# Partition-order spread of keys and queries, key buffer cleared in the feed-forward stage, last batch summed in its residual rows, pads by SyncE

## The edit

- Keys and queries are written to `spread` with the partition as the outer dimension, and the key buffer's order of heads changes with it. For the first batch ScalarE issues the stores and loads of the queries.
- GpSimd clears the key buffer in two parts between the scatters of the first feed-forward stage, where VectorE and GpSimd cleared it after the stage. `mid` is read before the attention weights are loaded, and some waits for these move later.
- The last batch takes its residual from `xb`, the rows it was normalised from, biased during its units; its statistics are taken tile by tile. The scatter of the batch before comes after the last accumulation, and the sums are copied to `stage` beside the routing.
- SyncE writes the pad rows with plain DMAs at a start read from `pad_pos`, where GpSimd scattered them.

```diff
-        spread = nc.dram_tensor("spread", [2, 2, 2 * HD, NQ, DC * S], F16, kind="Internal").ap()
+        spread = nc.dram_tensor("spread", [2, 2, NQ, 2 * HD, DC * S], F16, kind="Internal").ap()
-        km16 = big[:, 0:H * S].bitcast(F16).rearrange("p (b h s) -> p b h s", b=2, h=H)
+        km16 = big[:, 0:H * S].bitcast(F16).rearrange("p (b q e m s) -> p b q e m s", b=2, q=NQ, e=2, m=DC)
...
 sync, ffn(n):
+                sp.wait_ge(pad_ready, n + 1)
+                for g in range(G):
+                    row = sp.value_load(pad_pos[0:1, g:g + 1], min_val=0, max_val=SPARE)
+                    sp.dma_start(sorted_rows[bass.ds(row, P), :], pads[:, g, :]).then_inc(pads_written, 16)
                 sp.wait_ge(tables_ready, n + 1)
...
-                sp.wait_ge(pads_scattered, 16 * G * (n + 1))
+                sp.wait_ge(pads_written, 16 * G * (n + 1))
...
 sync, spread_keys(b, par):
-                    sp.dma_start(spread[0, l].rearrange("r q n -> q r n"), kt[:, l]).then_inc(k_out, 16)
-                sp.wait_ge(q_ready, (b + 1) * DC)
-                for l in range(2):
-                    sp.dma_start(spread[1, l].rearrange("r q n -> q r n"), qt[:, l]).then_inc(q_out, 16)
+                    sp.dma_start(spread[0, l].rearrange("q r n -> (q r) n"), kt[:, l].rearrange("p c s -> p (c s)")).then_inc(k_out, 16)
+                if b:
+                    sp.wait_ge(q_ready, (b + 1) * DC)
+                    for l in range(2):
+                        sp.dma_start(spread[1, l].rearrange("q r n -> (q r) n"), qt[:, l].rearrange("p c s -> p (c s)")).then_inc(q_out, 16)
                 sp.wait_ge(k_out, (b + 1) * 32)
...
-                        sp.dma_start(km[par][r:r + HD, h::2, :],
-                                     spread[0, part_, HD * h:HD * (h + 1)].rearrange("i q (m s) -> i (q m) s", m=DC)).then_inc(km_loaded, 16)
+                        sp.dma_start(km[par][r:r + HD, :, h].rearrange("p q m s -> p q (m s)"),
+                                     spread[0, part_, :, HD * h:HD * (h + 1)].rearrange("q i n -> i q n")).then_inc(km_loaded, 16)
 sync, spread_queries(b, par):
-                    sp.dma_start(qs[par][r:r + 2 * HD], spread[1, part_].rearrange("r q (m s) -> r (q m) s", m=DC)).then_inc(qs_loaded, 16)
+                    sp.dma_start(qs[par][r:r + 2 * HD].rearrange("p (q m) s -> p q (m s)", q=NQ), spread[1, part_].rearrange("q r n -> r q n")).then_inc(qs_loaded, 16)
...
 sync, batch:
-                    load_batch(b + 2)
+                    load_batch(min(b + 2, B - 1))
...
-                if not first_:
+                if not first_ and not last:
                     sp.wait_ge(scattered[1], b * (16 * TB))
-                sp.dma_start(stage[:, :, 0:D], rows_of(b)).then_inc(res_loaded, 16)
+                if not last:
+                    sp.dma_start(stage[:, :, 0:D], rows_of(b)).then_inc(res_loaded, 16)
...
 sync, after ffn(0) (the five loads stood ahead of the wait for y_scattered):
+            sp.wait_ge(d_done, NS * E)
+            sp.wait_ge(w_saved, 16 * NGU)
             sp.wait_ge(y_scattered, 16 * NS)
             load_batch(0)
-            sp.wait_ge(apads_made, 3)
-            sp.wait_ge(km_zero, 1)
+            (loads of wv_s, wo_s, bo_s, bv_t, nbias)
+            sp.wait_ge(apads_made, 2)
+            sp.wait_ge(km_zero, 2)
+            sp.wait_ge(k_ready, DC)
+            spread_keys(0, 0)
             sp.wait_ge(xa_ready, (prep_use(0) + 1) * TB)
             load_batch(1)
-            sp.wait_ge(k_ready, DC)
-            spread_keys(0, 0)
-            spread_queries(0, 0)
             shift_values(0, 0)
...
 sync, after attention:
-            for g in range(G):
-                if g == G - 1:
+            for g in (2, 3, 0, 1):
+                if g == 3:
                     sp.wait_ge(res_ready, B * TB + OPEN)
+                if g == 0:
+                    sp.wait_ge(rows_ready, 1)
                 (reload of the saved weights of group g)
...
 gpsimd, ffn(0):
+                half = H * S // 2
+                low, high = -(-half // RW), -(-2 * half // RW)
+                with pool.Fori(0, low + 2) as j:
+                    put(j)
+                pool.memset(big[:, 0:half], 0.0).then_inc(km_zero, 1)
+                with pool.Fori(low + 2, high + 1) as j:
+                    put(j)
+                pool.memset(big[:, half:2 * half], 0.0).then_inc(km_zero, 1)
+                for j in range(high + 1, NS):
                     put(j)
...
-            pool.wait_ge(w_saved, 16 * NGU)
+            pool.wait_ge(qk_scaled, 2)
             pool.memset(va[0], 0.0).then_inc(apads_made, 1)
-            pool.memset(big[:, H * S // 2:H * S], 0.0).then_inc(apads_made, 1)
...
 gpsimd, side(s, b, par):
+                if s == "residual_next":              # unit 14 of the last batch
+                    bias_residual(b, xb, xb_loaded, B + 1)
...
 gpsimd, end of attention (the last batch's side steps no longer hold "scatter"):
             accumulate(B - 1, 1, NWIN - 2)
-            bias_residual(B - 1)
             accumulate(B - 1, 1, NWIN - 1)
-            power(route_use(B - 1), ln_t[:, 5, :], stage[:, :, C_RSTD], B + 1)
+            scatter_rows(B - 1)
+            power(route_use(B - 1), ln_t[:, 5, :], ln_t[:, 4, :], B + 1)
             scatter(2 * B - 1, route_use(B - 1), stage, B, scattered[1])
-            scatter_pads(1)
...
 scalar, before attention:
+            act.wait_ge(q_ready, DC)
+            for l in range(2):
+                act.dma_start(spread[1, l].rearrange("q r n -> (q r) n"), qt[:, l].rearrange("p c s -> p (c s)")).then_inc(q_out, 16)
+            act.wait_ge(apads_made, 2)
             for t in range(TB):
                 copy_v(0, 0, t)
+            act.wait_ge(q_out, 32)
+            for t, part_ in enumerate((0, 0, 1)):
+                r = 2 * HD * t
+                act.dma_start(qs[0][r:r + 2 * HD].rearrange("p (q m) s -> p q (m s)", q=NQ), spread[1, part_].rearrange("q r n -> r q n")).then_inc(qs_loaded, 16)
...
 tensor, before the first projection (both waits now stand ahead of the bias product):
-            pe.wait_ge(aw_loaded, 16 * ATTN_LOADS)
-            pe.wait_ge(apads_made, 3)
             pe.wait_ge(qk_scaled, 2)
...
 vector, tables(n, tot):
-                nc.vector.tensor_copy(pad_pos[:], padf[:])
+                nc.vector.tensor_copy(pad_pos[:], padf[:]).then_inc(pad_ready, 1)
 vector, after ffn(0):
-            nc.vector.memset(big[:, 0:H * S // 2], 0.0).then_inc(km_zero, 1)
 vector, end of attention:
-            for t in range(TB):
-                add_residual(B - 1, t)
-            dve.wait_ge(res_ready, B * TB + OPEN)
             dve.wait_ge(pos_ready, 2 * B - 1)
-            whole(stats_route(B + 1, stage, stage_i, (B - 1) * TB))
-            norm_route(route_use(B - 1), stage)
+            for t in range(TB + 1):
+                if t < TB:
+                    add_residual(B - 1, t, xb)
+                if t:
+                    dve.wait_ge(res_ready, (B - 1) * TB + t + OPEN)
+                    i = nc.vector.bn_stats(stats[:, t - 1, :], xb[:, t - 1, 0:D])
+            whole(norm_stats(B + 1, xb, mean_b[:], i))
+            normalise(route_use(B - 1), xb, mean_b[:], ln_t[:, 4, :])
+
+            dve.wait_ge(scattered[1], (B - 1) * 16 * TB)
+            nc.vector.tensor_copy(stage_i[:, :, C_TOK], token_no[:, (B - 1) * TB:B * TB])
+            nc.vector.tensor_copy(stage[:, :, C_MEAN], mean_b[:])
+            nc.vector.tensor_copy(stage[:, :, C_RSTD], ln_t[:, 4, :])
+            nc.vector.tensor_copy(stage[:, :, 0:D], xb).then_inc(rows_ready, 1)
```

More of the change, by code:

```diff
@@ L241, in macaron_kernel @@
         scattered = [sem("scattered1"), sem("scattered2")]
-        totals_done, table_step, tables_ready, pads_scattered = (sem("totals_done"), sem("table_step"),
-                                                                 sem("tables_ready"), sem("pads_scattered"))
+        totals_done, table_step, tables_ready, pads_written = (sem("totals_done"), sem("table_step"),
+                                                                 sem("tables_ready"), sem("pads_written"))
+        pad_ready = sem("pad_ready")
         xs_loaded, xn_ready, x_high, x_split, x_turned = (sem("xs_loaded"), sem("xn_ready"), sem("x_high"), sem("x_split"),
@@ L277, in macaron_kernel @@
         batch_open, unit_open, scatter_open = sem("batch_open"), sem("unit_open"), sem("scatter_open")
+        rows_ready = sem("rows_ready")
         def prep_use(b):
@@ L334, in macaron_kernel @@
         ROUTE_LAST = dict(residual=6, o0=8, o1=9, add0=9, o2=10, add1=10, r_stats0=10, o3=11, add2=11, r_stats1=11, add3=12,
-                          r_stats2=12, r_stats3=13, r_norm=13, r_norm0=15, r_norm1=16, turn_route0=17, copy_route0=17,
-                          turn_route1=17, copy_route1=17, logits0=18, logits1=18, logits2=19, logits3=19, exp_logits=19, pick0=20,
-                          pick1=21, choose0=21, choose1=22, rank=23, rank_base=24, place=24, scatter=24)
```

(74 more changed lines are left out.)

## What the kernel has to compute

```python
x = hidden_states                                   # [8, 512, 256] f32
x = x + 0.5 * ffn(layernorm(x))
x = x + attention(layernorm(x))
x = x + 0.5 * ffn(layernorm(x))

def ffn(x):          # 4 groups of 2 experts; a token goes to its best group
    mv, mi = normalised_top_k(sigmoid(x @ macro_w), 1)
    uv, ui = normalised_top_k(sigmoid(einsum('td,gde->tge', x, micro_w)), 2)
    w = group and expert weights of each token
    h = silu(x @ gate_w[e]) * (x @ up_w[e])          # 256 -> 512
    return sum over e of w[:, e] * (h @ down_w[e])   # 512 -> 256

def attention(x):    # 16 heads of 16; windows of 128 tokens at a stride of 64
    q, k, v = x @ Wq + bq, x @ Wk + bk, x @ Wv + bv
    for each window (the last one counts twice):
        p = softmax(q_win @ k_win.T / 4 + pos_bias)
        merged[window] += p @ v_win
    return (merged / counts) @ Wo + bo
```

## Where the time went without the edit

| | |
|---|---|
| Measured time, median of 3 runs | 1353.22 us (1348.62 to 1354.01) |
| Profiled execution, its own time | 1357.0 us |
| Its span | 1355.3 us |
| PE busy | 1094.5 us (81%) |
| DVE busy | 897.5 us (66%) |
| ACT busy | 670.0 us (49%) |
| POOL busy | 346.2 us (26%) |
| Chain that ended last | PE 63%, DVE 8%, issue 5%, POOL 4%, DMA 4%, ACT 4% |

### Its profile

How to read it: one execution, slowest core, us unless ns; L and a number is a source line. 1 busy time by engine, 2 the same in 40 slices (tenths; PEclk the granted TensorE clock), 3 DMA queues, 4 the chain that set the end, 5 groups by cost and what they waited for, 6 DMA issues and landing times.

```text
span 1355.3 us, 30430 instructions
## 1 busy us (share of the span) xinstructions
PE 1094.5 (81%) x7627; PEld 704.3 (52%) x7628; DVE 897.5 (66%) x3515; ACT 670.0 (49%) x2354; POOL 346.2 (26%) x576
## 2 busy tenths in 40 slices
PE   4423099999999349998999989898853699999995
PEld 3422045556656225566666566666533366566653
DVE  5688855555555529898888889888944455555551
ACT  1004433333333128988878888788840233333331
POOL 3411401111111402325352625343442011111111
PEclk9999999999999679898989899998975899999997
DMA  8810157776555341440413132322007355555562
GB/s 271 304 39 16 55 120 187 184 177 151 116 118 114 109 101 38 112 101 20 133 50 101 59 92 70 81 91 61 33 32 279 79 123 115 117 122 115 117 118 47
DMA packets 249940, 148.00 MB, mean 109 GB/s; under 512 B 194736, under 2 KB 228656, under 8 KB 249072
## 3 DMA queue, kind: packets, MB, share of 16 engines
q1 hardware_dynamic: 243024, 128.04, 38.5%
q0 software_dynamic: 6816, 18.81, 4.4%
HBM read 58.26 MB, written 36.36 MB: 70 GB/s over the span
## 4 chain that ended last, share of the span: by engine, by line
PE 63%; DVE 8%; issue 5%; POOL 4%; DMA 4%; ACT 4%; SPq 1%; DVEq 0%; POOLq 0%; ACTq 0%
PE bank L1005 25%; PE bank L1015 13%; PE bank L963 6%; PE bank L1080 5%; PE bank L1142 4%; ACT w_all L929 3%; PE bank L1115 3%; PE bank L1102 3%; DVE w_all L1592 2%; PE bank L1153 2%; PE bank L977 1%; DVE w_all L1611 1%; DVE xa L1285 1%; DVE w_all L1517 1%; POOL sorted_rows L608 1%
## 5 line engine op out<-in xcount | busy, mean ns | idle before, releaser
L1005 PE MATMUL bank<-w_all,ctxt 128*128 x1680 | 388.4, 382 | 47.4 <-DMA ctxt<-ctxt 45.8
L929 ACT ACTIVATE w_all<-w_all 128x128 f32<-128x128 f32 x896 | 348.2, 391 | 100.0 <-DVE w_all L1592 97.8
L1005 PEld LDWEIGHTS bank<-w_all,ctxt 128*128 128x128 f16 x1680 | 165.2, 98 | 222.2 <-issue 55.9
L1592 DVE CUSTOM_DVE_ANT_0 w_all<-bank,w_all 128x128 f32<-128x128 f32 x896 | 205.7, 286 | 71.5 <-PE bank L1115 65.1
L1426 DVE SCALAR_TENSOR_TENSOR hb<-bank,ew,sl 128x512 f32<-128x512 f32 x140 | 105.1, 751 | 192.1 <-ACT sl L824 191.8
L1015 PE MATMUL bank<-w_all,qs 128*128 x1680 | 208.1, 274 | 5.5 <-DVE yt L1445 3.6
L824 ACT ACTIVATE sl<-bank,back 128x512 f32<-128x512 f32 x140 | 96.2, 687 | 200.1 <-PE bank L1005 200.1
L1015 PEld LDWEIGHTS bank<-w_all,qs 128*128 128x128 f16 x1680 | 164.8, 98 | 55.3 <-issue 7.0
L929 ACT ACTIVATION_READ_ACCUMULATOR w_all<-w_all 128x1 f32 x896 | 168.5, 188 | 0.0
L1611 DVE COPY w_all<-bank 128x512 f32<-128x512 f32 x224 | 153.8, 687 | 2.2 <-PE bank L963 2.2
L963 PE MATMUL bank<-ident,w_all 128*128 128x128 f32 x896 | 148.7, 292 | 4.7 <-ACT w_all L929 4.4
(11 more groups left out here) (215 smaller groups left out, 1404.4 us busy)
## 6 DMA issues: line engine op xcount, KB each, us to landing
big<-sorted_rows SPq DMA_DIRECT2D x70, 130.5 KB
saved<-w_all SPq DMA_DIRECT2D x16, 512.0 KB, 2.7
w_all<-saved SPq DMA_DIRECT2D x4, 2048.0 KB, 14.4
big<-spread SPq DMA_DIRECT2D x48, 128.0 KB, 5.1
w_all<-mid SPq DMA_DIRECT2D x9, 512.0 KB, 4.6
big<-in_L_attn_hidden_states SPq DMA_DIRECT2D x8, 512.0 KB, 4.6
w_all<-in_L_ffn_gate_w SPq DMA_DIRECT2D x8, 512.0 KB, 11.2
w_all<-in_L_ffn_up_w SPq DMA_DIRECT2D x8, 512.0 KB, 10.4
```

The costliest lines, as they stand in the source:

```text
L929: a = nc.scalar.activation(prob[:, u % NB, h], sbias[:, u % NB, h], ACT.Exp, bias=nmax[:, u % NB, h:h + 1], scale=-1.0, accum_out=rsum[:, ...
L1005: mm = nc.tensor.matmul(bank[2 * e + w][:], xt[:, par, hx, c, :], flat(gu16[:, bass.ds(g * E + e, 1), w, hw, c, :]), start=(i == 0), stop= ...
L1592: i = nc.vector.tensor_tensor_reduce(out=sbias[:, u % NB, h], in0=bank[u % 2][:, h * W:(h + 1) * W], in1=nbias[:, head(u, h)], scale=1.0, ...
```

## On the chip

Run time went down by 1.7%.

The changed kernel takes 1331.72 us (median of 4 runs, 1329.27 to 1335.58) against 1352.53 us beside it (1348.62 to 1354.01): a ratio of 0.9834, 95% interval 0.9803 to 0.9864, that is 18 to 27 us less. The profiled execution took 1329.27 us in all, the fastest of its runs, and that of before 1357.0, slower than all its timed ones. So the two spans lie 27.8 us apart, more than the medians. The first product of the last stage came 24.4 us sooner (1034.16 instead of 1058.52); 3.0 of the other 3.4 lie between the third last scatter and the end, where the code is the same.

What follows compares the result with a forecast made beforehand. The prediction took TensorE and the engines around it to bound the long stages, with the gain at the joints where TensorE stands still. Sum: 1353.2 - 9.5 (into attention) - 14.9 (out of it), about 1329 us, range 1319 to 1338.

Steps and rivals of the forecast that it cites:

- Load order and clearing: Feed-forward to attention: attention loads behind the last scatter, key-buffer clearing moved (costing about 2 us); net gain 2.5 us.
- Query store: Feed-forward to attention: storing queries in partition order, from ScalarE and not behind the keys, gains 7 us of 10.59.
- End of the last batch: Attention to feed-forward: later scatters gain about 3.9 us, residual load and bias off the path about 4.8.
- the residual's part: Attention to feed-forward: waiting for residual rows (3.77 us) and adding bias (2.17 us) leave the path; about 4.8 counts.
- tile-wise statistics: Attention to feed-forward: statistics of the last batch taken tile by tile gain 1 us.
- Pads: Start of the last stage: pads written early by SyncE let the first tile load go near 1047, gaining 5.2 us.
- the first joint: Before the first stage: pad scatters leave here too, but VectorE is still splitting weights, so nothing counted.
- The way to the slower side: Attention: 2 KB query-load pieces make seven later batches each wait 4 us, about 1357 us; chance of slower 0.02.

## Looking back

### Why the forecast held, and which terms were off

**The time.** Forecast were 1329 us and 24.4 us of gain; measured were 1331.72 us and 20.8 (18 to 27 by the ratio's interval, 0.9803 to 0.9864). The direction and the place were right: TensorE's standing time at the two joints around attention. In the traces the first tile load of the last stage comes 24.5 us sooner. That this meets the 24.4 is in part luck: 2.7 us of it lie in no term of the forecast (0.7 before the first of these joints, 1.2 in the projections, 0.8 within attention), and the places that were counted gave 21.8.

**Main cause.** Three waits on the path became shorter or went: that of the first batch's scores for the keys' and queries' way through DRAM, that of the last batch's output projection for a scatter and the residual rows, and that of the last stage's first load for the pad rows. Put back alone, the old order of keys and queries in DRAM made the kernel 1345.28 us; the changed one would take 1333.4 there, by its ratio to the kernel before. TensorE's wait for the first scores was 19.0 us with the old order put back, 16.4 in the kernel before, and 10.6 in the changed one (9.4 to 13.3 over six traces with the new order). The old end of the last batch cost 9.4 us in its trace, and pads scattered by GpSimd 4.2. In time the last two gave 1340.7 and 1340.9 us, with runs so spread that only the traces size them.

**Load order and clearing, forecast 2.5 us: right.** The last scatter fell from 6.44 to 2.40 us once the attention weights' loads came behind it (two of the five loads were issued ahead of it, three while it ran). The clearing between the scatters, put at about 2 us without a row for it, took back 2.4 (from the third last scatter's start to the last one's, 8.19 us before and 10.62 after). The normalised rows reach TensorE 2.7 us sooner after the third last scatter. About 1.4 us of that came behind the load of the rows, where GpSimd no longer clears while VectorE works out the means. In the kernel before, that step of VectorE ended only with GpSimd's clearing (466.05 and 466.03 us in the span); after the change it took 0.17 us:

```profile
462.47 3.56 POOL L650 MEMSET big<- 128x4096 f32 x1
...
464.41 1.64 DVE L1274 TENSOR_SCALAR mean_b<-ln_t 128x4 f32<-128x4 f32 x1
```

So the rows' arrival and GpSimd's clearing bounded that step together. With the clearing back after the stage, but behind a wait for VectorE that the kernel before did not have, the gain was 0.2, as GpSimd's two clearings then ended last.

**Query store, forecast 7 us: too large, and one reason for it wrong.** The store did shrink as forecast, from 10.59 us in the chain to a median of 2.3 from issue to landing: from the end of the query projections to the first query load's issue it went from 12.7 us to 4.9. But the step took the rest of the path as unchanged, and part was given back: from that issue to the scores it went from 8.1 us to 10.5, as the last query load took 9.43 us instead of 7.09. ScalarE also issued the loads only behind its copies of the values. From the end of the query projections to the first scores it was 20.8 us before (481.79 to 502.55) and 15.4 after (477.22 to 492.66): 5.3. Another 1.2 us at this joint came from shorter projections, 10.22 to 9.05 us, at a mean granted clock of 0.71 before and 0.81 after; a run with SyncE issuing the queries had 10.23 again, so I count them as no gain. The forecast also named ScalarE's issue as a help: with SyncE issuing them it was 13.0 us from store to scores, with ScalarE 13.9 (13.8 to 16.6 over four traces). Why the loads took longer stays open: without the next rows and shifted values beside it the last query load took 8.36 us, 1.1 less than in the changed kernel's trace, and four traces of one code lie between 9.34 and 11.93.

What the order does is seen in the DMA view: about a quarter of the 16 engines at 101 GB/s with an outermost dimension of 4, nearly all at some 370 GB/s with one of 128. The Trainium skill, "DMA: Bandwidth & Descriptors", section "Why a DMA increments its semaphore by 16 and not by 1", says that a DMA is split over the largest number of engines, up to 16, that divides the slowest dimension of both its patterns. By that, the old store has four engines and the new one sixteen; the trace agrees. The same page of the Trainium skill, in its section "Issuing engines are not separate DMA queues", says that a second issuing engine saves only issue time; the 13.0 against 13.9 us agree.

**End of the last batch, forecast 8.7 us for scatter and residual: 7.9.** From the factors of the last window but one, a product on TensorE, to the output projection it went from 13.35 to 5.50 us. With the old end put back alone it was 13.6. TensorE's wait for GpSimd's scatters fell by the 3.9 us forecast (5.15 to 1.25), so the residual's part was 4.0 and not 4.8. The tile-wise statistics gave about 1, as forecast: from the end of the last sum to the step behind them 1.56 us before and 0.70 after.

**Pads, forecast 5.2 us: 4.6.** From the last data scatter to the first load it went from 8.9 us to 4.3, and was 8.5 with GpSimd scattering the pads again. SyncE reads each start before it can issue, so its four writes went out over some 4.7 us and the last landed at 1026.96. The last data scatter started at 1023.44, so the first load waited for the pads still and went at 1027.76.

**At the first joint nothing was counted, and 0.3 us came.** There the first tile load went 5.7 us sooner, and the weight split on VectorE still ended last.

**The way to the slower side did not come.** Pieces of 2 KB were feared for the query loads; from the first scores to the factors of the last window but one it took 499.7 us before and 498.9 after. In both traces TensorE waited for these loads only once, for the first batch, so no later batch did.

### What to carry to other kernels

Look at the busy share of the DMA engines beside the rate of a slow transfer: a flat quarter at a steady rate, with nothing else in flight, pointed here to the shape of the transfer's outermost dimension and not to its size. At a joint between stages, follow each engine's own list of work; with the clearing back in its late place the rest of the change brought 0.2 us at this joint, and 2.7 with both moved. A term on a chain of transfers is best forecast with the next transfer's new neighbours, since here the store landed early and the loads behind it ran beside others and gave back 2.4 us.

### What was not expected of the hardware

- VectorE's second eight scalings of 128x64 took 4.38 us before, ending at 462.58, while GpSimd cleared a buffer beside them from 459.45 to 462.54, and 1.38 us after, without it.
- While only keys and queries load (the run with the next rows loaded later, 485 to 493 us), the DMA view shows nearly all engines busy at mostly 100 to 200 GB/s, against some 370 for the stores of the same data. Each key load fills 16 partitions and each query load 32; whether that is the reason was not tried.
- The last two products of a feed-forward stage, the same 24 matmuls each, took 3.05 and 4.57 us in the profiled run before and 3.00 and 2.93 after. The mean granted clock was 0.64 in the one of 4.57 us and 1.00 in the three others. This is part of the 3.0 us by which the two traces differ behind the third last scatter, where the code is the same.
